# Attention, layer norm and routed feed-forward: TensorE's odd work over units 0 to 7, values in pairs of chunks

## The diff under test

The eight corrections move from units 1 and 2 (four each) to units 1, 2, 4 and 6 (two each, at chunks 3 and 7). In units of 512 queries the values of two chunks are multiplied together, after the fourth of four groups, and the odd work of each chunk comes one group behind that chunk. Unit 0's value projections come in halves, the token routing's logits in two parts, and sums and ranks move by a chunk or a unit. GpSimd's fill of `toep` stands behind the first block's inverse roots. VectorE's copies follow the new order.

```diff
--- before.py
+++ after.py
@@ -66,8 +66,8 @@
 SAFE = 36.0
 CONST_STEPS = 26
 
-CORRECTIONS = {1: [(0, 0), (0, 1), (0, 2), (0, 3)], 2: [(1, 0), (1, 1), (1, 2), (1, 3)]}
-CORRECTION_CHUNKS = [3, 4, 6, 7]
+CORRECTIONS = {1: [(0, 0), (0, 1)], 2: [(0, 2), (0, 3)], 4: [(1, 0), (1, 1)], 6: [(1, 2), (1, 3)]}
+CORRECTION_CHUNKS = [3, 7]
 
 SPLITS = {1: (1, 0), 2: (1, 1), 4: (0, 0), 5: (0, 1)}
 
@@ -81,14 +81,13 @@
 NGROUPS = len(STARTS)
 RING = 16
 
-
 VALUES = [[] for _ in range(NGROUPS)]
 OTHERS = [[] for _ in range(NGROUPS)]
 for m, at in enumerate(CHUNK_AT):
     tiles = ITS[m // KC // ITER_UNITS][2]
     if tiles == ST:
-        VALUES[(at + tiles - 1) // GROUP].append(m)
-        OTHERS[(at + tiles - 1) // GROUP].append(m)
+        VALUES[(CHUNK_AT[m | 1] + tiles - 1) // GROUP].append(m)
+        OTHERS[(at + tiles) // GROUP].append(m)
     elif m < len(CHUNK_AT) - 2:
         VALUES[(CHUNK_AT[m | 1] + tiles - 1) // GROUP].append(m)
         OTHERS[(CHUNK_AT[m | 1] + tiles) // GROUP].append(m)
@@ -527,13 +526,13 @@
                 nc.gpsimd.tensor_tensor(rstd[:, 0:n], var_eps[:, 0:n], expo[:, 0:n], ALU.pow).then_inc(rstd_ready, 1)
 
             for it, (_, first, nt) in enumerate(ITS):
-                if it == 0:
-                    pool.wait_ge(corr_ready, B * NG)
-                    nc.gpsimd.memset(toep[:].rearrange("p h c -> p (h c)"), ONES_PAIR).then_inc(k_filled, 1)
                 for k in range(2):
                     pool.wait_ge(var_ready, it * 2 + k + 1)
                     settle(pool)
                     inverse_roots(nt)
+                if it == 0:
+                    pool.wait_ge(corr_ready, B * NG)
+                    nc.gpsimd.memset(toep[:].rearrange("p h c -> p (h c)"), ONES_PAIR).then_inc(k_filled, 1)
                 pool.wait_ge(x1_ready, it + 1)
                 settle(pool)
                 tiles = slice(first, first + nt)
@@ -751,8 +750,8 @@
                 if c == KC - 1:
                     last.then_inc(unit_done, 1)
 
-            def turn_values(slot, i):
-                for c in range(4):
+            def turn_values(slot, i, cs=range(4)):
+                for c in cs:
                     tok = (4 * i + c) * P
                     last = nc.tensor.matmul(slot[:, c * E:(c + 1) * E], xt_sb[:, tok:tok + P],
                                             wqkv_sb[:, 2 * E:3 * E], start=True, stop=True)
@@ -770,7 +769,6 @@
                 n = b * NG + g
                 if n == 0:
                     pe.wait_ge(aux_loaded[0], 16)
-                    pe.wait_ge(v_copied, 4)
                 if n > 0:
                     pe.wait_ge(corr_copied, n)
                 for kc, cols in ((KC - 1, slice(0, 2 * P)), (KC - 2, slice(P, 2 * P))):
@@ -802,12 +800,13 @@
                     last = nc.tensor.transpose(bank[:, 0, t * P:(t + 1) * P], y_ln[:, t, :], ident[:])
                 last.then_inc(y_ln_turned, 1)
 
-            def route_logits(it):
+            def route_logits(it, tiles=None):
                 pe.wait_ge(y_ln_t_copied, it + 1)
-                for t in range(ITS[it][2]):
+                for t in range(ITS[it][2]) if tiles is None else tiles:
                     last = nc.tensor.matmul(bank[:, 0, t * NE:(t + 1) * NE], y_ln_t[:, t * P:(t + 1) * P], wr_c[:],
                                             start=True, stop=True)
-                last.then_inc(logits_ready, 1)
+                if t == ITS[it][2] - 1:
+                    last.then_inc(logits_ready, 1)
 
             def route_ranks(it):
                 pe.wait_ge(mask_ready, it + 1)
@@ -819,20 +818,21 @@
                     last = nc.tensor.matmul(o, tri[:], mask[:, t, :], start=False, stop=True)
                 last.then_inc(ranks_ready, 1)
 
+            def corrections_to(u):
+                return sum(len(done) for at, done in CORRECTIONS.items() if at <= u)
+
             def bank_is_free(u):
 
                 if u == 0:
                     pe.wait_ge(v_copied, 2)
                 elif u == 1:
-                    pe.wait_ge(v_copied, 4)
+                    pe.wait_ge(v_copied, 6)
                 else:
                     pe.wait_ge(out_read, u - 1)
                 if u - 1 in CORRECTIONS:
-                    pe.wait_ge(corr_copied, sum(len(done) for at, done in CORRECTIONS.items() if at < u))
+                    pe.wait_ge(corr_copied, corrections_to(u - 1))
                 if u == 4:
                     pe.wait_ge(bias_ready, 2)
-                if u == 7:
-                    pe.wait_ge(base_read, 2)
                 if u == 8:
                     pe.wait_ge(bias_ready, 4)
                 if u > 4 and u % ITER_UNITS == 2:
@@ -848,11 +848,13 @@
                     turn_outputs(u - 1)
                 if u > 0 and c == (5 if short else 3):
                     pe.wait_ge(out_read, u)
-                if u == 0 and c in (1, 3):
-                    if c == 3:
-                        pe.wait_ge(v_copied, 3)
-                    turn_values(bank[:, 1, :], 2 + c // 2)
+                if u == 0 and c % 2 == 1:
+                    if c > 1:
+                        pe.wait_ge(v_copied, c // 2 + 2)
+                    turn_values(bank[:, 1, :], 2 + c // 4, range(c // 2 % 2 * 2, c // 2 % 2 * 2 + 2))
                 if u in CORRECTIONS and c in CORRECTION_CHUNKS:
+                    if it >= 0 and u % ITER_UNITS == 2 and c == CORRECTION_CHUNKS[1]:
+                        pe.wait_ge(ranks_read, it + 1)
                     correction(*CORRECTIONS[u][CORRECTION_CHUNKS.index(c)], 1 - u % 2)
                 if u == 3 and c == 3:
                     sums(0, 0)
@@ -861,19 +863,23 @@
                     if c == 7:
                         pe.wait_ge(bias_ready, 1)
                     turn_correction(0, c // 2 - 2, 0)
-                if u == 6 and c == 6:
-                    pe.wait_ge(ranks_read, 1)
-                    sums(1, 1)
-                if u == 7 and c in (4, 6):
-                    if c == 6:
+                if u == 7 and c == 3:
+                    sums(1, 0)
+                if u == 7 and c in (5, 7):
+                    pe.wait_ge(base_read, 2)
+                    if c == 7:
                         pe.wait_ge(bias_ready, 3)
                     turn_correction(1, c // 2 - 2, 0)
                 if it >= 0 and u % ITER_UNITS == 1:
                     if c == (5 if short else 3):
                         turn_y(it)
-                    if c == (7 if short else 5):
+                    if c == 7 and short:
                         route_logits(it)
-                if it >= 0 and u % ITER_UNITS == 2 and c == (5 if short else 4):
+                    if c in (5, 6) and not short:
+                        route_logits(it, range(2 * c - 10, 2 * c - 8))
+                if it >= 0 and u % ITER_UNITS == 2 and c == 5:
+                    if u in CORRECTIONS:
+                        pe.wait_ge(corr_copied, corrections_to(u) - 1)
                     route_ranks(it)
 
             pe.wait_ge(bank_read, 1)
@@ -1122,9 +1128,13 @@
 
             copy_values(1, bank[:, 1, :])
             split(raw[0], 0, HIGH)
-            copy_values(2, bank[:, 1, :])
-            copy_values(3, bank[:, 1, :])
-            dve.wait_ge(v_copied, 4)
+            for i in range(4):
+                half = i % 2
+                dve.wait_ge(v_ready, 3 + i)
+                nc.vector.tensor_copy(v_slots(2 + i // 2)[:, 2 * half:2 * half + 2],
+                                      bank[:, 1, 2 * half * E:(2 * half + 2) * E].rearrange("p (c h d) -> p c h d", c=2, d=D)
+                                      ).then_inc(v_copied, 1)
+            dve.wait_ge(v_copied, 6)
             for b in range(B):
                 va = v_aug[:, b * KC:(b + 1) * KC, :].rearrange("p c (h w) -> p h w c", w=VW)
                 vs = [vsum[:, b, k].rearrange("p (h d) -> p h d", d=D) for k in range(3)]
@@ -1289,6 +1299,7 @@
                 if u == 8:
                     dve.wait_ge(bias_ready, 4)
                 if u == 7:
+                    take_base(1, 0)
                     own(nc.vector.tensor_copy(bias_out[:, KC + 2:2 * KC, :], ubase[:, 1, 2:3, :].broadcast_to([P, KC - 2, E])))
                     for st in range(2):
                         add_correction(1, st, 0)
@@ -1298,10 +1309,14 @@
                     center(it)
                     if short:
                         copy_unit(u)
+                    elif u in CORRECTIONS:
+                        copy_corrections(CORRECTIONS[u][:1], 1 - u % 2)
                     first_norm(it)
                     if short:
                         take_unit(u)
                     else:
+                        if u in CORRECTIONS:
+                            copy_corrections(CORRECTIONS[u][1:], 1 - u % 2)
                         second_norm(it)
                         read_unit(u)
                 elif it >= 0 and u % ITER_UNITS == 1:
@@ -1317,9 +1332,11 @@
                     else:
                         read_unit(u)
```

(6 more changed lines are left out.)

## What the kernel has to compute

```python
def attn(x, Wq, Wk, Wv, bias_table, gamma, beta):      # x is (2, 1024, 128), 16 heads of 8
    q, k, v = (heads(x @ W.T) for W in (Wq, Wk, Wv))
    a = softmax(einsum('bhsd,bhtd->bhst', q, k) * 128 ** -0.5)
    a = a + bias_table[i - j + S - 1]                   # added behind the softmax
    out = einsum('bhst,bhtd->bhsd', a, v)
    return layernorm(out) * gamma + beta

def ffn(x, Wr, W1, W2):                                 # 8 experts, top 2
    idx, w = top2(x @ Wr.T)                             # weights by softmax
    rows = x[sorted by expert], cut into 8 equal chunks
    eo = gelu(rows @ W1[e]) @ W2[e]
    return scatter_add(eo * w)

x = layernorm(x + attn(x)); x = layernorm(x + ffn(x))
```

## Where the time went without the edit

| | |
|---|---|
| time, median of 3 runs | 373.75 us (373.38 to 375.89) |
| profiled execution | 375.78 us, its span 374.0 us |
| TensorE (PE) busy | 340.4 us, 91% |
| ScalarE (ACT) busy | 272.2 us, 73% |
| VectorE (DVE) busy | 130.6 us, 35% |
| GpSimd (POOL) busy | 111.7 us, 30% |

### Profiler output for the unedited kernel

One profiled execution on the slowest core, in us unless ns is written; L12 is line 12 of the kernel. 1 busy time (PEld: TensorE's weight loads), 2 busy tenths in 40 slices (PEclk: granted clock), 3 DMA queues, 4 the chain that ended last, 5 costly groups with the idle time before them and its releaser, 6 DMA issues.

```text
span 374.0 us, 6788 instructions
## 1 busy us (share of the span) xinstructions
PE 340.4 (91%) x2746; PEld 134.1 (36%) x2749; DVE 130.6 (35%) x493; ACT 272.2 (73%) x327; POOL 111.7 (30%) x146
## 2 busy tenths in 40 slices
PE   7779999999999999999999999998589999999590
PEld 4322222222232222122222353343234677786240
DVE  4855123226344213613110752443641122222042
ACT  2579999999999999999999999997122442222014
POOL 9100350301100440200260206304155076647522
PEclk9989999999999999999999999999659999999896
DMA  4767539970030013400010001000003243331253
GB/s 141 202 194 191 128 137 376 388 211 2 1 89 4 21 37 88 117 0 3 7 52 2 2 2 37 23 3 30 1 30 115 92 142 121 128 115 43 60 206 112
DMA packets 21629, 34.15 MB, mean 91 GB/s; under 512 B 2685, under 2 KB 15484, under 8 KB 21468
## 3 DMA queue, kind: packets, MB, share of 16 engines
q1 hardware_dynamic: 15980, 16.64, 15.3%
q0 software_dynamic: 5184, 16.34, 12.8%
q10 hardware_dynamic: 432, 0.72, 0.6%
HBM read 13.12 MB, written 14.27 MB: 73 GB/s over the span
## 4 chain that ended last, share of the span: by engine, by line
ACT 45%; PE 43%; DVE 6%; issue 2%; DMA 2%; POOL 1%; DVEq 0%; ACTq 0%; POOLq 0%
ACT probs L656 43%; PE bank L747 10%; PE s L950 7%; PE s L955 7%; PE s L736 6%; PE s L695 3%; PE bank L779 1%; DVE qk_max L1050 1%; PE bank L808 1%; PE bank L695 1%; DMA xt_sb<-in_x_t 1%; DVE stats L1181 1%; PE s L703 1%; PE bank L765 1%; POOL by_slot L580 1%
## 5 line engine op out<-in xcount | busy, mean ns | idle before, releaser
L656 ACT ACTIVATE probs<-s 128x1024 f32<-128x1024 f32 x256 | 236.7, 1174 | 5.6 <-PE s L736 3.8
L747 PE MATMUL bank<-probs,v_aug 128*16 128x512 f32 (+1 forms) x1280 | 135.9, 515 | 1.3 <-DVE v_aug L1074 0.8
L549 POOL DMA_INDIRECT by_rank<-pay,row_idx x32 | 31.2, 977 | 82.2 <-DVE pay L1273 74.0
L679 ACT ACTIVATE probs<-s 128x512 f32<-128x512 f32 x32 | 19.1, 597 | 45.5 <-PE s L950 45.5
L736 PE MATMUL s<-q_all,toep 64*128 64x256 bf16 (+1 forms) x384 | 46.2, 311 | 3.1 <-ACT probs L656 0.2
L736 PE MATMUL s<-q_all,k_all 64*128 64x512 bf16 x256 | 42.2, 387 | 2.8 <-ACT probs L656 1.3
L747 PEld LDWEIGHTS bank<-probs,v_aug 128*16 128x16 f32 x1280 | 24.5, 95 | 46.3 <-issue 38.8
L580 POOL DMA_INDIRECT by_slot<-xt_sb,meta_to x32 | 30.8, 963 | 23.5 <-DVE xt_sb L1383 13.6
L736 PEld LDWEIGHTS s<-q_all,toep 64*128 64x128 bf16 x384 | 13.3, 94 | 49.8 <-ACT probs L656 40.3
L955 PE MATMUL s<-w_g,probs 128*128 128x128 f32 x256 | 29.8, 275 | 0.8 <-ACT probs L679 0.8
L955 PEld LDWEIGHTS s<-w_g,probs 128*128 128x128 f32 x256 | 29.1, 192 | 1.6 <-issue 1.6
(11 more groups left out here) (193 smaller groups left out, 275.1 us busy)
## 6 DMA issues: line engine op xcount, KB each, us to landing
by_rank<-xg POOLq DMA_DIRECT2D x1, 8580.0 KB, 27.5
w_g<-in_w SPq DMA_DIRECT2D x16, 256.0 KB, 3.0
q_all<-part SPq DMA_DIRECT2D x24, 128.0 KB, 5.3
toep<-in_bias_toeplitz SPq DMA_DIRECT2D x1, 2048.0 KB, 10.1
v_aug<-by_slot SPq DMA_DIRECT2D x4, 512.0 KB, 5.4
k_all<-part SPq DMA_DIRECT2D x12, 128.0 KB, 2.5
toep<-part SPq DMA_DIRECT2D x12, 128.0 KB, 2.5
xb<-in_x_rows POOLq DMA_DIRECT2D x1, 1024.0 KB, 7.6
```

The source lines that it names most:

```text
L549: pool.indirect_dma_start(out=by_rank, in_=pay[k][:, t, :], in_offset=None, out_offset=bass.IndirectOffsetOnAxis(ap=row_idx[:, k, t:t + 1] ...
L656: nc.scalar.activation(probs[:, at:at + GROUP, :], GROUPS[g % BUFS], ACT.Exp, scale=SCALE).then_inc(probs_ready, 1)
L679: nc.scalar.activation(h_t[c % 2][:, f, :], SLOTS[f], ACT.Gelu).then_inc(gelu_done, 1)
L747: last = nc.tensor.matmul(bank[OW * hh:OW * hh + VW, u % 2, 0:nt * P], v_aug[:, b * KC + c, h * VW:(h + 1) * VW], probs[:, at, i * nt * P: ...
```

## Expected

The prediction put the chain to unit 8 on the path, with TensorE and ScalarE nearly balanced in units 0 to 11: 373.75 - 5 (smoothing) + 8 (wait) + 1 (clock) = 377.75 us, predicted as 378 us, range 372.5 to 383.

## On the chip

Change in run time: +3.8%.

| | before | after |
|---|---|---|
| time, median of 6 runs | 373.94 us (373.38 to 375.89) | 388.58 us (387.0 to 389.65) |
| profiled execution, its span | 375.78 us, 374.0 us | 387.0 us, 385.2 us |
| ratio to before | | 1.038 (95% interval 1.035 to 1.042) |
| PE busy | 340.4 us, 91% | 335.4 us, 87% |
| ACT busy | 272.2 us, 73% | 272.8 us, 71% |

A forecast was written before the change was run, and what follows sets the result against it.

The forecast's parts named there:

- The chain to unit 8: Before unit 8: last correction, `toep` fill, keys, queries and landing take 20.9 us against 11.3 us of groups; about 9 us wait.
- The size that it then entered: At unit 8: 8 us for TensorE's wait, from a range of 7 to 8, plus 1 us for a lower clock.
- the clock: Behind the pause at unit 8: TensorE's granted clock may fall, 1 us more at a guess.
- The gain of 5 us: Units 0 to 11: odd work spread into plain chunks' slack saves 4 us before unit 8 and 1 us after it.

## Review

### Why the prediction was wrong

The forecast was slower, 378 us with a range of 372.5 to 383; it took 388.58 us against 373.94. The direction was right, and so was the mechanism behind most of the loss; a gain that was set against it did not exist, and a second wait was not seen. The main cause of the 14.6 us is that unit 8's queries were sent 12 key transfers later: the keys go into `toep`, the buffer that holds the bias table until the last correction, and the queries stand behind them in SyncE's program. Moving only the first half of the queries ahead of those transfers brought the changed kernel to 377.45 us, 11.1 us less.

- **The chain to unit 8: seen, with parts a little off.** The prediction summed correction 0.8, fill 3.5, keys 8.7, queries 5.4 and landing 2.5 us, 20.9 us, against 13 groups or 11.3 us of work in between, and forecast a wait of about 9 us (its own sum gives 9.6). TensorE waited 8.8 us. The chain's parts came out as 3.5, 8.3 (133.8 to 142.1), 4.7 (142.1 to 146.8) and 3.1 us behind a correction of 0.8 us, and the work in between lasted 11.9 us (129.3 to 141.2).
- **The size that it then entered: a little low.** It took 8 us for the wait, on the thought that issuing would be faster without other traffic, and 1 us for the clock. Issuing was 0.4 + 0.7 us shorter than summed, but landing took 0.6 us longer, and the wait was 8.8 us. The clock cost 1.5 us: behind the wait TensorE ran at a mean granted clock of 0.59 for 5 us. 10.3 us in ScalarE's gaps stand against 9.
- **The gain of 5 us: the step that failed.** The prediction read 1.52 us for a chunk without odd work and 2.17 us for one with it, and concluded that plain chunks hold slack that odd work could use. But 2.17 + 1.52 = 3.69 us is 4 exponentials at 0.92 us: the short chunk is TensorE catching up on what the long one left, while ScalarE lived on its three buffers. A long run of exponentials shows the pace directly: (41.49 - 1.03) / 44 = 0.92 us from start to start before, (29.49 - 1.03) / 31 = 0.92 us after, with 1.03 us for the last one. 256 of them are 237 us in both kernels, and all idle time ahead of them was 5.6 us before. So the slack was TensorE's alone and worth nothing. The Trainium skill, "ScalarE: Activation LUTs", section "What ACT_TABLE_LOAD costs", gives an ACTIVATE with immediate operands 186 ns + 0.833 ns per element and back-to-back ones an overlap of 93 ns; an estimate from it is 0.95 us from start to start for 1024 elements. The trace has 0.92 us, and that is the figure used here. With only the values of two chunks multiplied together, put on the kernel before, it took 375.22 us, ratio 1.004 (1.000 to 1.008); with the whole change less its two waits it took 375.72 us, ratio 1.0003 (0.998 to 1.003). Neither shows a gain.
- **A wait that the sum put at nothing: the second miss.** Value copies in halves end 4 us later, VectorE's sums stand behind them and ahead of its copy of unit 0's output, and TensorE waits 2.3 us for that copy; 3.57 us of idle ScalarE. Moving the sums behind the copy alone gave 385.95 us, 2.6 us less by the medians and 4.0 us by the ratios to the kernel before. With queries and sums moved both, the kernel was as fast as before: the two waits are the whole loss, within the interval.
- **The miss added up.** The forecast was 4 us slower and the kernel was 14.6 us slower. Of the 10.6 us between them, 5 us are the gain that was not there, 1.3 us the wait and the clock at unit 8, and 3.6 us the unseen wait; 0.7 us are left over.
- **What stays open.** The spans of the two profiled executions differ by 11.2 us, the medians by 14.6 us. The profiled execution of the changed kernel was the fastest of its six, and that of the kernel before, at 375.78 us, was slower than all but one of its six. They also began differently: attention started at 19.2 us before and at 18.0 us after. Of the six traces of this case, the three with a start at 19.2 to 19.5 us have 1.5 to 2.45 us of early gaps (the kernel before, and the changed one with the sums moved and with both moved), and the three with a start at 17.8 to 18.0 us have 0.9 us or less. So the early gaps of 2.45 us that closed in the changed kernel's trace go with the early start, and the change is not shown to have closed them. From the first exponential to the last run of nine, which leaves the start out but not the early gaps, the traces take 232.2 us before and 232.2 with both moved, two late starts; 243.0 with the sums moved, the third; and 244.8 after, 234.7 with the queries moved and 232.5 with the pairing alone, three early ones. How long the kernel before takes with an early start is in no trace. A late start in most executions of the changed kernel could be the rest of the 14.6 us; no trace of it shows one. Open too is what some executions with the pairing alone lost: four of ten took 377.9 to 379.1 us.

### What to carry to other kernels

Take an engine's pace from the spacing of a long run of its own instructions, not from the shortest step of the engine that feeds it: with buffers in between, a short step after a long one is a repayment. When a change makes a buffer free later, follow the program of the queue that waits for it and look at what stands behind: here ready queries paid for late keys. And before spreading work, count what the limiting engine idles in that stretch; ScalarE's 5.6 us of idle ahead of its exponentials were the ceiling of any gain from feeding it better.

### What was not expected of the hardware

The recorded length of an exponential fell from 1174 to 1055 ns on average, to 1057 ns with the pairing alone, and the spacing stayed at 0.92 us, so the recorded mean is no measure of the cost. The granted clock fell behind a short wait too: after TensorE's 2.3 us wait, which ended at 41.4 us, it was 0.50 from 42 to 44 us, and 16 value matmuls took 2.40 us instead of 1.91. Over 40 to 50 us its mean was 0.83; it was 1.00 in the kernel before and 1.00 again with the sums moved, where that wait is gone. "TensorE: Matmul & The Clock Gate" in the Trainium skill, section "What's actually happening", says that the clock has only two levels, 1.2 and 2.4 GHz. The trace agrees so far: 0.50 stands for 145 to 154 us and 42 to 44 us, 1.00 for 155 to 160 us, and the means of 0.83 and 0.59 are of stretches in which it changed; score matmuls behind the long wait took up to 631 ns where the longest was 387 ns before.
